# Transposing LN2 rows unsplit, and LN1's variance from a Gram matrix, in a one-layer language-model tower

## The diff under test

Four things are done. (1) x2 is transposed as it is, in eight blocks (channels 0..127 and 64..191) instead of twelve. ScalarE copies each of the two banks to x2_t rounded to f32r, and VectorE writes the low parts directly from PSUM, bank minus rounded copy. VectorE's part comes after the states, the mask and the gate product instead of before them. (2) LN1's variance is e'Ge with G the 64x64 Gram matrix of the centred up-projection, made once at the start: one product of 128 columns for each token tile in one bank, times e, summed over 128 entries, divided by 192. (3) The four transposed embedding tiles go to one bank with one copy. (4) The statistics product of head pair 1 is issued after both parts of the second layer (tiles 0 and 1) instead of between them.

The job list shrinks from 54 to 51 and is filled up with three idle places in the middle, at positions 25 to 27. By that the transposed embeddings stand at position 28, where the job before them in the bank is the state products of pair 1 (before: position 26, the group statistics of pair 0). The first scores of pair 1 stand at 30, where the job before them is the key projection of pair 2, second half (before: position 29, the state products of pair 1).

```diff
+IDLE = (None, 0, 1, 0)
...
-    jobs += scores[0] + [gate(0)] + [("x2_t_ready", c, 3, BACK) for c in range(3)] + [rotary(1, 2), outs[0]]
+    jobs += scores[0] + [gate(0)] + [("x2_t_ready", c, 2, BACK) for c in range(2)] + [rotary(1, 2), outs[0]]
...
-    jobs += [hidden(2), rotary(2, 1)] + [("emb_t_ready", k, 2, NEXT) for k in range(2)] + [hidden(3)] + scores[1]
-    jobs += [gate(2)] + [("ln1_steps", k, 10, NEXT) for k in (1, 3)] + [hidden(4), rotary(2, 2), outs[1]]
+    jobs += [hidden(2), rotary(2, 1)] + [("emb_t_ready", 0, 1, NEXT)] + [hidden(3)] + scores[1]
+    jobs += [gate(2)] + [("ln1_steps", 0, 4, NEXT)] + [hidden(4), rotary(2, 2), outs[1]]
...
+    while len(jobs) % RING:
+        jobs.insert(len(jobs) // 2, IDLE)
...
+        if name is None:
+            continue
...
             def x2_evac(b):
...
-                for c in range(3):
-                    act.wait_ge(s_x2T, 3 * b + c + 1)
-                    nc.scalar.activation(x2_t[:, c, :], back_bank(b, "x2_t_ready", c)[:, :], ACT.Copy).then_inc(s_x2t, 1)
+                for c, rows in ((0, slice(0, P)), (1, slice(D - P, P))):
+                    act.wait_ge(s_x2T, 2 * b + c + 1)
+                    nc.scalar.activation(x2_t[rows, c, :], back_bank(b, "x2_t_ready", c)[rows, :], ACT.Copy)\
+                        .then_inc(s_x2hi, 1)
...
-            def h_for_statistics(b):
-                for k in range(2):
-                    pe.wait_ge(s_embt, 2 * b + k + 1)
-                    o = take(pe, b - 1, "ln1_steps", 2 * k + 1)
-                    for t in (2 * k, 2 * k + 1):
-                        last = embed(o[:, (t % 2) * D:(t % 2 + 1) * D], emb_t, t, True)
-                    last.then_inc(s_hstat, 1)
+            def gram_products(b):
+
+                pe.wait_ge(s_embt, b + 1)
+                o = take(pe, b - 1, "ln1_steps", 0)
+                for t in range(NT):
+                    at = slice(t * P, (t + 1) * P)
+                    last = mm(o[:, at], emb_t[:, at], gram[:, :, :].rearrange("p s r -> p (s r)"), start=True, stop=True)
+                last.then_inc(s_hstat, 1)
...
             def turn_x2(b):
 
-                pe.wait_ge(s_x2s, 2 * (b + 1))
-                for c in range(3):
+                pe.wait_ge(s_x2, NT * (b + 1))
+                for c, at in ((0, slice(0, P)), (1, slice(D - P, D))):
                     o = take(pe, b + 1, "x2_t_ready", c)
                     for t in range(NT):
-                        last = nc.tensor.transpose(o[:, t * P:(t + 1) * P], x2_split[:, t, c * P:(c + 1) * P].bitcast(fp32),
-                                                   ident[:, :])
+                        last = nc.tensor.transpose(o[:, t * P:(t + 1) * P], x2[:, t, at], ident[:, :])
                     last.then_inc(s_x2T, 1)
...
-                gn_moments(i, 1)
                 if has_back:
                     second_layer(b, 1)
+                gn_moments(i, 1)
...
             def statistics_ln1(b):
-                banks = [bank_of("ln1_steps", 1), bank_of("ln1_steps", 3)]
-                layer_statistics(b, ln1_st, ln1_mv, ln1_ve, s_ln1, banks, s_hstat)
+
+                dve.wait_ge(s_hstat, b + 1)
+                V.tensor_tensor(ln1_pr[:, :, :].rearrange("p t (s r) -> p t s r", s=2),
+                                bank_of("ln1_steps", 0)[:, :].rearrange("p (t s r) -> p t s r", t=NT, s=2),
+                                emb[:, :].rearrange("p (t r) -> p t r", t=NT).unsqueeze(2).broadcast_to([P, NT, 2, R]), ALU.mult)\
+                    .then_inc(s_ln1, 1)
+                dve.wait_ge(s_ln1, 4 * b + 1)
+                V.tensor_reduce(ln1_ss[:, :], ln1_pr[:, :, :], mybir.AxisListType.X, ALU.add).then_inc(s_ln1, 1)
+                dve.wait_ge(s_ln1, 4 * b + 2)
+                V.tensor_scalar(ln1_ve[:, :], ln1_ss[:, :], 1.0 / D, LN_EPS, ALU.mult, ALU.add).then_inc(s_ln1, 1)
...
-            def split_x2(b):
-                dve.wait_ge(s_x2, NT * (b + 1))
-                if later(b):
-                    dve.wait_ge(s_x2T, 3 * b)
-                split(x2_split[:, :, 0:D], x2_split[:, :, D:2 * D], x2[:, :, :], s_x2s, 2 * b)
+            def low_x2(b):
+
+                for c, rows, to in ((0, slice(0, P), (slice(0, P), 2)), (1, slice(D - P, P), (slice(0, D - P), 1))):
+                    dve.wait_ge(s_x2hi, 2 * b + c + 1)
+                    V.tensor_tensor(x2_t[to[0], to[1], :], back_bank(b, "x2_t_ready", c)[rows, :], x2_t[rows, c, :].bitcast(fp32),
+                                    ALU.subtract).then_inc(s_x2t, 1)
...
-                if has_back:
-                    split_x2(b)
                 states(i, 0)
                 mask(i, 0)
                 gate_product(i, 0)
+                if has_back:
+                    low_x2(b)
```

More of the change, by code:

```diff
@@ L137, in build @@
         norm_t = sb("norm_t", [P, T], f32r)
-        ln1_st = sb("ln1_st", [P, NT, 6])
-        ln1_mv = sb("ln1_mv", [P, NT, 2])
+        gram = sb("gram", [P, 2, R], f32r)
+        ln1_pr = sb("ln1_pr", [P, NT, 2 * R])
+        ln1_ss = sb("ln1_ss", [P, NT])
         ln1_ve = sb("ln1_ve", [P, NT])
@@ L166, in build @@
         x2 = sb("x2", [P, NT, D])
-        x2_split = sb("x2_split", [P, NT, 2 * D], f32r)
         x2_t = sb("x2_t", [P, 3, T], f32r)
@@ L241, in build @@
         s_x2 = sem("x2_ready")
-        s_x2s = sem("x2_split_ready")
+        s_x2hi = sem("x2_t_high")
         s_x2T = sem("x2_transposed")
@@ L263, in build @@
         SPARE = [k for k in range(RING) if k not in {job(name, index) % RING for name, index in (
-            ("emb_t_ready", 0), ("emb_t_ready", 1), ("ln1_steps", 1), ("ln1_steps", 3), ("norm_t_ready", 0))}]
-        SET_UP, SET_CEN, SET_W, SET_FC1 = 2, 4, 4 + 2 * RING, 6 + 2 * RING
+            ("emb_t_ready", 0), ("ln1_steps", 0), ("norm_t_ready", 0))}]
+        SET_UP, SET_CEN, SET_G, SET_W, SET_FC1 = 2, 4, 6, 6 + 2 * RING, 8 + 2 * RING
         NQ = NCLS // 2
@@ L390, in _ @@
             load(fc1_stage[0:D - P, F:2 * F], a["fc1_t"][P:D, :], s_const)
-            load(fc1_stage[D - P:P, F:2 * F], a["fc1_t"][0:2 * P - D, :], s_const)
-            load(fc1_stage[:, 2 * F:3 * F], a["fc1_t"][D - P:D, :], s_const)
+            load(fc1_stage[D - P:P, F:2 * F], a["fc1_t"][P:D, :], s_const)
+            load(fc1_stage[:, 2 * F:3 * F], a["fc1_t"][0:P, :], s_const)
             load(fc1_b[:, :], a["fc1_b"], s_const)
@@ L482, in rsqrt_ln1 @@
             def rsqrt_ln1(b):
-                pool.wait_ge(s_ln1, 10 * b + 9)
+                pool.wait_ge(s_ln1, 4 * b + 3)
                 nc.gpsimd.tensor_tensor(ln1_rstd[:, :], ln1_ve[:, :], neg_half[:, :], ALU.pow).then_inc(s_ln1p, 1)
@@ L512, in body @@
                 if has_next:
-                    pool.wait_ge(s_ln1, 10 * (i + 1))
+                    pool.wait_ge(s_ln1, 4 * (i + 1))
                     gather(i + 1)
@@ L552, in emb_evac @@
                     act.wait_ge(s_keep, b)
-                for k in range(2):
-                    act.wait_ge(s_embT, 2 * b + k + 1)
-                    nc.scalar.activation(emb_t[:, k * 256:(k + 1) * 256], bank_of("emb_t_ready", k)[:, 0:256],
-                                         ACT.Copy).then_inc(s_embt, 1)
+                act.wait_ge(s_embT, b + 1)
+                nc.scalar.activation(emb_t[:, :], bank_of("emb_t_ready", 0)[:, :], ACT.Copy).then_inc(s_embt, 1)
             def keep_embeddings(i):
@@ L560, in keep_embeddings @@
                     act.wait_ge(s_hres, 2 * i)
-                act.wait_ge(s_embt, 2 * i + 2)
+                act.wait_ge(s_embt, i + 1)
                 nc.scalar.activation(emb_keep[:, :], emb_t[:, :].bitcast(fp32), ACT.Copy).then_inc(s_keep, 1)
@@ L637, in x2_norm @@
                     act.wait_ge(s_xc, 16 * b)
-                    act.wait_ge(s_x2s, 2 * b)
+                    act.wait_ge(s_x2T, 2 * b)
                 act.wait_ge(s_ln2, 10 * b + 10)
@@ L753, in turn_embeddings @@
                 pe.wait_ge(s_embsplit, 2 * (b + 1))
-                for k in range(2):
-                    o = take(pe, b - 1, "emb_t_ready", k)
-                    for t in (2 * k, 2 * k + 1):
-                        last = nc.tensor.transpose(o[:, (t % 2) * P:(t % 2 + 1) * P], emb_split[:, t, :].bitcast(fp32),
-                                                   ident[:, :])
-                    last.then_inc(s_embT, 1)
+                o = take(pe, b - 1, "emb_t_ready", 0)
+                for t in range(NT):
+                    last = nc.tensor.transpose(o[:, t * P:(t + 1) * P], emb_split[:, t, :].bitcast(fp32), ident[:, :])
+                last.then_inc(s_embT, 1)
             def embed(o, source, t, starts):
@@ L913, in hidden @@
                 if m == 0:
-                    pe.wait_ge(s_x2t, 3 * (b + 1))
+                    pe.wait_ge(s_x2t, 2 * (b + 1))
                 o = take(pe, b + 1, "hidden_ready", m)
@@ L970, in body @@
                 if has_next:
-                    h_for_statistics(i + 1)
+                    gram_products(i + 1)
                 if has_back:
@@ L1022, in _ @@
```

(22 more changed lines are left out.)

## What the kernel has to compute

```python
h = einsum('bsr,dr->bsd', embed_table[input_ids], proj_up)      # rank 64 -> 192
h = h + attn(_layernorm(h), Wq, Wk, Wv, Wg, Wo, ...)
x2 = _layernorm(h)
patch_out = gelu(x2[:, 6:] @ fc1_w.T + fc1_b) @ fc2_w.T + fc2_b  # rows 0..5 take another path
out = h + concatenate([cls_out, patch_out], axis=1)
def _layernorm(x, eps=1e-05):
    return (x - mean(x)) / sqrt(var(x) + eps)
```

## Baseline

| what | value |
|---|---|
| median of three runs | 1788.53 us (1787.06 to 1788.91) |
| the profiled execution, its own time | 1788.93 us |
| span of the profiled execution | 1787.1 us |
| TensorE (PE) busy | 1687.0 us, 94% |
| VectorE (DVE) busy | 1368.9 us, 77% |
| ScalarE (ACT) busy | 869.9 us, 49% |
| GpSimd (POOL) busy | 735.2 us, 41% |
| chain that ended last | PE 70%, DVE 18%, ACT 6%, issue 5% |
| granted TensorE clock, mean | 0.987 |

### Its profile

One profiled execution on the slowest core, in us unless ns is written; L12 is line 12 of the kernel. 1 busy time (PEld: TensorE's weight loads), 2 busy tenths in 40 slices (PEclk: granted clock), 3 DMA queues, 4 the chain that ended last, 5 costly groups with the idle time before them and its releaser, 6 DMA issues.

```text
span 1787.1 us, 38699 instructions
## 1 busy us (share of the span) xinstructions
PE 1687.0 (94%) x12640; PEld 1510.5 (85%) x12640; DVE 1368.9 (77%) x3295; ACT 869.9 (49%) x1586; POOL 735.2 (41%) x678
## 2 busy tenths in 40 slices
PE   6889999999999999999999999999999999999988
PEld 3778888888888888888888888988888888888877
DVE  3787787887778888777888877878887787787752
ACT  3354544555454455454455545445554544555533
POOL 1444443444443444444344444434444433444320
PEclk9799999999999999999999999999999999999999
DMA  7000000000000000000000000000000000000032
GB/s 209 4 4 12 12 9 11 7 8 12 12 12 9 8 11 8 12 12 11 10 7 12 8 12 12 10 11 7 8 11 12 12 9 7 9 11 12 9 120 78
DMA packets 45092, 34.40 MB, mean 19 GB/s; under 512 B 10320, under 2 KB 40976, under 8 KB 44880
## 3 DMA queue, kind: packets, MB, share of 16 engines
q1 hardware_dynamic: 40976, 29.94, 5.9%
q0 software_dynamic: 4096, 4.20, 1.3%
HBM read 21.24 MB, written 12.88 MB: 19 GB/s over the span
## 4 chain that ended last, share of the span: by engine, by line
PE 70%; DVE 18%; ACT 6%; issue 5%; DMA 1%; DVEq 0%; POOL 0%; ACTq 0%; POOLq 0%
PE resid L930 11%; PE ring L865 7%; PE resid L896 6%; PE ring L918 6%; PE ring L854 5%; PE ring L877 4%; PE ring L920 3%; PE ring L843 3%; PE ring L810 3%; PE ring L907 3%; DVE rot_c L1158 3%; ACT x L641 2%; PE ring L811 2%; DVE rot_s L1159 2%; PE ring L881 2%
## 5 line engine op out<-in xcount | busy, mean ns | idle before, releaser
L504 POOL TENSOR_TENSOR kr<-rot_c,rot_s 128x512 f32<-128x512 f32 x192 | 243.0, 1272 | 313.0 <-DVE rot_s L1154 312.9
L504 POOL TENSOR_TENSOR q_t<-rot_c,rot_s 128x512 f32<-128x512 f32 x192 | 244.4, 1273 | 303.7 <-DVE rot_s L1159 303.7
L930 PE MATMUL resid<-fc,hid 128*128 128x192 f32 x1536 | 286.3, 332 | 0.6 <-ACT hid L655 0.4
L930 PEld LDWEIGHTS resid<-fc,hid 128*128 128x128 f32 x1536 | 247.9, 190 | 17.8 <-ACT hid L655 9.8
L655 ACT ACTIVATE hid<-ring,fc_b 128x512 f32<-128x512 f32 x192 | 132.1, 688 | 163.8 <-PE ring L920 162.2
L1158 DVE TENSOR_TENSOR rot_c<-ring,cos_q 128x512 f32<-128x512 f32 x192 | 132.2, 688 | 103.1 <-ACT rot_s L616 100.4
L865 PE MATMUL ring<-q_t,k_t 128*128 128x128 f32 x1536 | 191.1, 278 | 0.0
L865 PEld LDWEIGHTS ring<-q_t,k_t 128*128 128x128 f32 x1536 | 184.2, 194 | 2.6
L606 ACT ACTIVATE k_t<-ring 128x512 f32<-128x512 f32 x192 | 104.5, 595 | 149.2 <-PE ring L843 149.2
L918 PE MATMUL ring<-x_t,fc_hi 128*128 128x512 f32 x576 | 176.0, 414 | 0.7 <-ACT x_t L649 0.7
L615 ACT ACTIVATE rot_s<-ring 64x512 f32<-64x512 f32 x192 | 114.1, 594 | 118.2 <-PE ring L811 113.5
(11 more groups left out here) (149 smaller groups left out, 3576.6 us busy)
## 6 DMA issues: line engine op xcount, KB each, us to landing
out<-res SPq DMA_DIRECT2D x32, 192.0 KB, 2.0
out<-res SPq DMA_DIRECT2D x32, 96.0 KB
out<-res SPq DMA_DIRECT2D x32, 91.5 KB
emb<-in_table,ids POOLq DMA_INDIRECT x128
sin_q<-in_sin_t SPq DMA_DIRECT2D x6, 256.0 KB, 7.2
sin_k<-in_sin_t SPq DMA_DIRECT2D x3, 512.0 KB, 6.7
sin_k<-in_ain_t SPq DMA_DIRECT2D x4, 384.0 KB, 5.0
sin_q<-in_ain_t SPq DMA_DIRECT2D x4, 384.0 KB, 6.6
```

The costliest lines, as they stand in the source:

```text
L504: nc.gpsimd.tensor_tensor(o, rot_c[:, n % 3, :], rot_s[:, n % 3, :], ALU.add).then_inc(s_rot, 1)
L930: last = mm(hb[t // 2][:, (t % 2) * D:(t % 2 + 1) * D], hid[:, m, t * P:(t + 1) * P], fc2[:, m, :], start=False, stop=m == NF - 1, skip_gr ...
```

## Expected

TensorE was taken to bound the kernel. Savings of 1.6 us a turn less 0.65 us for the ring's idle places leave 0.95 us, 31 times 29 us, plus about 2 us at the end: 1757 us, range 1738 to 1776.

## Measured

The kernel now needs 2.2% less time.

The kernel after the change takes 1749.66 us, median of four runs (1748.56 to 1750.94), against 1788.72 us for the kernel before on the same chip: 39.1 us less. The ratio is 0.9783, 95% interval 0.9766 to 0.98. The profiled execution has a span of 1747.4 us, and its mean granted TensorE clock is 0.986 (before 0.987), so the clock explains nothing.

What follows compares the result with a forecast made beforehand.

Steps and rivals of the forecast that it cites:

- TensorE bounds the kernel, and what leaves it comes back nearly whole: TensorE, busy 94% of the span and 70% of the chain: work or waits removed there return nearly whole, 31 or 32 times.
- The wait for the split, put at 0.7 us a turn from the table of waits: TensorE's wait for the split of x2 goes: 22.1 us over 31 turns without the longest, 0.7 us each.
- Four fewer transposes, 0.45 us: x2 transposes on TensorE: twelve take 1.53 us, about 0.11 us from start to start; four fewer save 0.45 us.
- Four fewer products for LN1, 0.45 us: LN1 statistics on TensorE: the Gram form drops four of eight products at 0.11 us pace, another 0.45 us a turn.
- The low parts are ready before the first hidden product: VectorE's low parts of x2 should be ready before the first hidden product, which follows two projections and the outputs.
- The ring's idle places take 0.65 us, as VectorE doesn't get earlier there: Embedding transposes wait for the states, scores for the rotation; VectorE is packed there, so TensorE loses about 0.65 us a turn.
- The later statistics product falls into slack: The later statistics product leaves VectorE waiting some 2 us, into slack it mostly has.
- LN1's shorter statistics lie off the path: LN1's shorter statistics were claimed to lie off the path; no saving was counted for them.
- About 2 us at the end: At the kernel's end, where the split was waited for longest, about 2 us more come back.
- The way to end slower: New ring waits and moved statistics product hold VectorE over 1.6 us a turn; about 1801 us at 2 us lost; slower 0.04.

## Review

### Why the prediction was right

The main cause: TensorE no longer waits for VectorE's split of the normed rows x2. With that part of the change alone the kernel took 1737.24 us against 1788.22 us, and with the four dropped transposes put back as extra work 1750.63 us: 37.6 us are waits that went, 13.4 us are transposes that went. The Gram form for LN1 alone gave 14.4 us. Against these stands the new placement of jobs in the PSUM ring, which costs about 23 us: with the three idle places that fill up the job list put where the dropped jobs had been, instead of in the middle, the whole change took 1726.41 us instead of 1749.66 us. The parts sum to 51.0 + 14.4 - 23.3 = 42.1 us; measured were 39.1 us, and the rest is within the intervals of these runs.

The prediction was 1757 us (1738 to 1776), faster with a chance of 0.93. Point by point:

- **TensorE bounds the kernel, and what leaves it comes back nearly whole.** Held. Each of the two parts taken alone moved the time by what its stretch on TensorE lost, times 31: 1.54 us for the unsplit x2 (48 us, with 2 us at the end 50; measured 51.0), 0.44 us for the Gram form (14 us; measured 14.4).
- **The wait for the split, put at 0.7 us a turn from the table of waits.** Right mechanism, too small a term: it is 1.11 us. Two things were missed. First, a row's idle time is counted from the modelled end of the matmul before. The last gate product started at 896.73 and lasted 0.40, but where nothing is waited for, the next product starts 0.23 us behind it (in the kernel after: 878.67 and 878.90). The transposes started at 897.85, so the true wait was 0.89 us, not the printed 0.72. Second, the split also held up VectorE's mask behind it, and the next projection needed the bank that the mask reads. With twelve transposes and no wait for a split the projection started 1.22 us after the first of them (878.06 to 879.28); before it was 1.44 us. That 0.22 us went as well. The rows of the kernel before show it: the first of the two masks (0.68 us) ends at 899.24, and the projection starts at 899.29. The sum of the two waits, 1.11 us, is shown by the run in which four transposes were put back; its division into 0.89 and 0.22 us is read from start times, and no run took the two apart.

```profile
896.41 0.48 PE L824 MATMUL ring<-norm_t,w_hi 128*128 128x512 f32 x1
...
898.56 1.28 DVE L1190 TENSOR_TENSOR probs<-ring,causal 128x512 f32<-128x512 f32 x2
...
899.29 0.50 PE L810 MATMUL ring<-norm_t,w_hi 128*128 128x512 f32 x1
```

- **Four fewer transposes, 0.45 us.** Held: 0.43 us.
- **Four fewer products for LN1, 0.45 us.** Held: 0.44 us.
- **The low parts are ready before the first hidden product.** Held, with 0.85 us to spare (881.74 against 882.59).
- **The ring's idle places take 0.65 us, as VectorE doesn't get earlier there.** Held: 0.66 us by the traces (0.48 us ahead of the embedding transposes, 0.18 us ahead of the scores). VectorE's states and key rotation end 4.70 and 6.46 us after the first group-statistics product, as before (4.70 and 6.47). Another 0.09 us, from the scores to gate product 2, was not foreseen; it also went when the idle places were moved. Together 0.75 us a turn, 23 us in time. That is the one part of the change that loses, and it has nothing to do with its arithmetic.
- **The later statistics product falls into slack.** Held. VectorE now waits much longer for it, and TensorE's stretches around it hardly changed: from the transposes of the normed embeddings to the next projection 4.70 us before (868.06 to 872.76) and 4.76 after (849.99 to 854.75), from there to the last statistics product 12.71 us (to 885.47) and 12.66 us (to 867.41). Without the ring's price a turn of the whole change is 2.01 us shorter than before, as much as the x2 part (1.58) and the Gram form (0.43) save alone, so nothing is left for the moved product to cost.
- **LN1's shorter statistics lie off the path.** Nothing speaks against it: the Gram form alone gave 14.4 us, and its four dropped products account for 14.
- **About 2 us at the end.** Held, 2.1 us.

The way to end slower, that the ring's waits and the moved product hold VectorE by more than 1.6 us a turn, did not come about: the ring's waits cost TensorE 0.75 us and the moved product nothing.

The mis-sized terms explain the miss of 7 us: 0.41 us more a turn than the 0.7 us of waiting, less the 0.09 us that the ring's placement cost beyond its term and some hundredths in the others, leaves 0.27 us, and 31 times that is 8 us. The two errors have opposite signs, so a part of the closeness of the forecast is luck.

The waits views show the same understatement for the ring, and the slack on VectorE (columns: engine and line, released by, us in total, times, longest). The first line is of the kernel before, the others of the kernel after:

```profile
DVE gn_hm L1208 <- PE ring L889: 23.3, 62, 0.7
...
DVE gn_hm L1222 <- PE ring L892: 83.9, 63, 2.1
...
PE ring L760 <- DVE state L1193: 9.6, 30, 0.6
```

The page of the kernel after, group of the scores (busy us, mean ns, idle us before):

```profile
L868 PE MATMUL ring<-q_t,k_t 128*128 128x128 f32 x1536 | 194.9, 281 | 1.0 <-DVE rot_s L1168 1.0
```

Printed idle ahead of the embedding transposes and the scores is 9.6 and 1.0 us; by start times their two waits cost 0.66 us x 31 = 20 us, and moving the idle places gave 23 us. VectorE's wait for the statistics product grew from 23.3 to 83.9 us and cost nothing: idle time of an engine with slack is no loss, and the idle time printed for TensorE was each time less than the wait cost.

The Trainium skill, "Perfetto Trace Analysis", section "Identifying the Most-Contended Engine", says that TensorE's matmul busy share is not a good measure of how close a kernel is to its limit, because the instructions are pipelined. This case agrees: the printed transposes of 0.28 us overlap, one starting every 0.11 us, and the time fell by 39.1 us while the busy share went from 94% to 95%.

### What to carry to other kernels

Price work and waits of TensorE from start to start between two fixed instructions, before and after; here the printed durations were too long (0.28 us against 0.11 us for a transpose) and the printed idle times too short (0.72 us against 0.89 us). When an operation of another engine is on the way to TensorE, look also at what stands behind it in that engine's order and which buffers that holds. When jobs leave a rotating set of buffers, keep each survivor's predecessor or check every new one: here three idle places in the middle of the list gave back 23 us of the 62 us that the rest of the change had won, and the same three places put where the dropped jobs had been gave back none that a trace shows.

### What the runs showed of the hardware that was not expected

A transpose of 128x128 float32 shows as 0.28 us in the rows, but its price in a stream is 0.11 us: four more of them cost 0.43 us a turn. The Trainium skill, "TensorE: Matmul & The Clock Gate", section "Part 4: PE-mode transpose", puts one (of bf16) at about 275 ns within a kernel; that agrees with the duration in the rows. An estimate by that figure makes the four worth 1.1 us; the measurement says 0.43 us.

A small VectorE operation on two SBUF tiles can stretch beside one of GpSimd. In the timeline of the kernel after, the same 128x1 operation takes 1.15 us in one place and 0.16 us in another:

```profile
836.86 1.26 POOL L509 TENSOR_TENSOR kr<-rot_c,rot_s 128x512 f32<-128x512 f32 x1 [1.38 <-DVE rot_s L1168]
836.99 1.15 DVE L1226 SCALAR_TENSOR_TENSOR gn_ve<-gn_hm,gn_sq 128x1 f32<-128x1 f32 x1
...
855.31 0.16 DVE L1226 SCALAR_TENSOR_TENSOR gn_ve<-gn_hm,gn_sq 128x1 f32<-128x1 f32 x1
```

The long one ends at 838.14, where GpSimd's addition ends (838.12). Of the 96 executions of this VectorE operation the 30 that start during such an addition have a median of 1.15 us, the other 66 one of 0.16 us. The Trainium skill, "SBUF — State Buffer", section "Who interferes with whom", states that a VectorE instruction with two SBUF inputs contends with a GpSimd instruction that reads SBUF, for a shared port pair that only one can hold. The rows agree. The long operation stands in VectorE's packed stretch ahead of the states and the key rotation, the two ends that the new ring placement made TensorE wait for; whether moving it would shorten that stretch was not tried.
